# The second feed-forward product by Strassen's seven block products, in groups of 256 tokens

## The diff under test

The third stage now works on pairs of chunks, `m` from 0 to 15: 256 tokens by 1024 outputs, four output tiles. The features and the weights are each taken as 2x2 blocks, and seven products of 16 matmuls (`cprod`) stand for eight. The sums of weight blocks T1 to T4 are made once: T1 and T2 on GpSimd, T3 and T4 on VectorE. The sums of feature blocks S1 to S4 are made for each `m`: S1 and S2 on VectorE, S3 and S4 on GpSimd (all four on VectorE for the first `m`). ScalarE copies a partial result from bank to bank, or to SBUF, three times per `m`; VectorE adds two partial results per `m`. `h_s` lies by token pairs, so that one feature load is 1 MB contiguous in 8 KB per partition, and a store of features writes runs of 1 KB in place of 2 KB. Five counts, gate and product stay as they were for each output tile. The last tile is not split any more.

```diff
...
-    h_s = nc.dram_tensor("h_s", [NS, P, NFT * SW], BF16, kind="Internal").ap()
+    h_s = nc.dram_tensor("h_s", [NCH // 2, P, NFT * 2 * CH], BF16, kind="Internal").ap()
...
+    CPROD = {1: ("a", 1), 2: ("a", 2), 3: ("c", 3), 4: ("b", 4), 5: ("c", 5), 6: ("b", 6),
+             7: ("b", 7)}
+    NO = 4 * NM
+    OUTS = ((0, 0), (0, 1), (1, 1), (1, 0))
...
+    def tv(t, q):
+        return t[:, q * 4 * FH:(q + 1) * 4 * FH].rearrange("p (f x) -> p f x", x=FH)
+
+    def hv(m, r, c):
+
+        return HF[m % 2][c][:].rearrange("p (f x) -> p f x", x=2 * CH)[
+            :, :, r * CH:(r + 1) * CH]
+
+    def sv(t, m):
+        return t[m % 2][:].rearrange("p (f x) -> p f x", x=CH)
+
+    def cbanks(m):
+
+        return (2, 1, 4) if m % 2 == 0 else (3, 0, 5)
...
+        def cprod(m, p, lo=0, hi=16):
+
+            a, b, c = cbanks(m)
+            o = bank[{"a": a, "b": b, "c": c}[CPROD[p][0]]]
+            if p == 1 and lo == 0:
+                if m < 2:
+                    e.wait_ge(v_h11, NQ - 1 + m)
                 else:
-                    e.wait_ge(v_u12, NQ - 2 + n)
-            for ft in range(lo, hi):
-                if n % 8 == 0 and ft % 8 == 0:
-                    e.wait_ge(d_hf[s % 2][ft // 8], 16 * (s // 2 + 1))
-                if n == 0 and ft % 2 == 0:
-                    e.wait_ge(d_pj[ft // 2], 16)
-                m = e.matmul(bank[3 + n % 3], hcols(s, ft, t), pjcols(ft, d * FH, (d + 1) * FH),
-                             start=ft == 0, stop=ft == NFT - 1)
-            if hi == NFT:
-                m.then_inc(p_pj, 1)
-
-        def pjl(h):
-
-            if h == 0:
-                e.wait_ge(v_ac, 5 * (NL - 3) + 5)
-            for ft in range(NFT):
-                m = e.matmul(lbank(h)[:, 0:HW], hcols(NS - 1, ft, 3),
-                             pjcols(ft, FH + h * HW, FH + (h + 1) * HW),
-                             start=ft == 0, stop=ft == NFT - 1)
-            m.then_inc(p_pl, 1)
+                    e.wait_ge(v_ac, 5 * (4 * (m - 2)) + 5)
+                e.wait_ge(d_hf[m % 2][0], 16 * (m // 2 + 1))
+            if p == 2:
+                e.wait_ge(a_cf, m + 1)
+                e.wait_ge(d_hf[m % 2][1], 16 * (m // 2 + 1))
+            if p == 3:
+                e.wait_ge(a_c5, m + 1)
+                if m == 0:
+                    e.wait_ge(v_s0, 2)
+                else:
+                    e.wait_ge(g_s4, m)
+            if p == 4:
+                e.wait_ge(v_c22, m + 1)
+            if p == 5:
+                if m < 2:
+                    e.wait_ge(v_u12, NQ - 1 + m)
+                else:
+                    e.wait_ge(v_c12, m - 1)
+                e.wait_ge(v_s1, m + 1)
+            if p == 6:
+                e.wait_ge(a_cf, m + 1)
+                e.wait_ge(v_s2, m + 1)
+            if p == 7:
+                e.wait_ge(a_cu, m + 1)
+                if m == 0:
+                    e.wait_ge(v_s0, 1)
+                else:
+                    e.wait_ge(g_s3, m)
+            for i in range(lo, hi):
+                if m == 0:
+                    if p == 1 and i % 2 == 0:
+                        e.wait_ge(d_pj[i // 2], 16)
+                    if p in (2, 3) and i % 2 == 0:
+                        e.wait_ge(d_pj[8 + i // 2], 16)
+                    if p in (4, 5, 6, 7) and i % 4 == 0:
+                        e.wait_ge({4: v_t4, 5: g_t1, 6: g_t2, 7: v_t3}[p], i // 4 + 1)
+                w = {1: hv(m, 0, 0), 2: hv(m, 0, 1), 3: sv(S4, m), 4: hv(m, 1, 1),
+                     5: sv(S1, m), 6: sv(S2, m), 7: hv(m, 1, 0)}[p][:, i, :]
+                if p in (1, 2, 3, 7):
+                    x = pjv({1: 0, 2: 16, 3: 16, 7: 0}[p] + i, 1, {1: 0, 2: 0, 3: 1, 7: 1}[p])
+                    x = x[:, 0, :]
+                else:
+                    x = {4: T4, 5: T1, 6: T2}[p][:, i * FH:(i + 1) * FH]
+                k = e.matmul(o, w, x, start=p in (1, 5) and i == 0, stop=i == 15,
+                             skip_group_check=True)
+            if hi == 16:
+                k.then_inc(p_m[p], 1)
...
-        pjs(0, 0, 8)
+        cprod(0, 1, 0, 8)
         prod(NQ - 1, 4)
-        pjs(0, 8)
+        cprod(0, 1, 8, 16)
+        cprod(0, 5)
+        cprod(0, 2)
+        cprod(0, 3)
         wom(0)
-        for n in range(1, NL):
-            pjs(n)
-            wom(n)
-        for h in range(2):
-            pjl(h)
-        wom(NL)
+        cprod(0, 6)
+        wom(1)
+        wom(2)
+        cprod(0, 7)
+        for m in range(1, NM):
+            cprod(m, 1)
+            cprod(m - 1, 4)
+            wom(4 * m - 1)
+            cprod(m, 5)
+            wom(4 * m)
+            cprod(m, 2)
+            cprod(m, 6)
+            wom(4 * m + 1)
+            cprod(m, 3)
+            wom(4 * m + 2)
+            cprod(m, 7)
+        wom(NO - 1)
+        cprod(NM - 1, 4)
...
+        cfork(0)
+        c5copy(0)
+        cucopy(0)
+        tanh(0)
+        tanh(1)
+        for m in range(1, NM):
+            cfork(m)
+            tanh(4 * m - 2)
+            c5copy(m)
+            tanh(4 * m - 1)
+            tanh(4 * m)
+            cucopy(m)
+            tanh(4 * m + 1)
+        tanh(NO - 2)
+        tanh(NO - 1)
...
+        def s1(m):
+            for c in range(2):
+                e.wait_ge(d_hf[m % 2][c], 16 * (m // 2 + 1))
+            if m == 0:
+                e.wait_ge(p_m[4], NQ - 8)
+            elif m == 1:
+                e.wait_ge(p_m[4], NQ)
             else:
+                e.wait_ge(p_m[5], NQ + m - 1)
+            e.tensor_tensor(out=sv(S1, m), in0=hv(m, 1, 0), in1=hv(m, 1, 1), op=ALU.add
+                            ).then_inc(v_s1, 1)
+
+        def s2(m):
+            e.wait_ge(v_s1, m + 1)
+            if m >= 2:
+                e.wait_ge(p_m[6], NQ + m - 1)
+            if m >= 3:
+                e.wait_ge(g_s4, m - 2)
+            e.tensor_tensor(out=sv(S2, m), in0=sv(S1, m), in1=hv(m, 0, 0), op=ALU.subtract
+                            ).then_inc(v_s2, 1)
+
+        def s3(m):
+            e.tensor_tensor(out=hv(m, 1, 0), in0=hv(m, 0, 0), in1=hv(m, 1, 0),
+                            op=ALU.subtract).then_inc(v_s0, 1)
+
+        def s4(m):
+            e.wait_ge(v_s2, m + 1)
+            e.tensor_tensor(out=sv(S4, m), in0=hv(m, 0, 1), in1=sv(S2, m), op=ALU.subtract
+                            ).then_inc(v_s0, 1)
+
+        def t3(q):
+            e.wait_ge(g_t1, q + 1)
+            for j in range(8 + 2 * q, 10 + 2 * q):
+                e.wait_ge(d_pj[j], 16)
+            e.tensor_tensor(out=pjv(4 * q, 4, 1), in0=pjv(16 + 4 * q, 4, 1),
+                            in1=pjv(4 * q, 4, 1), op=ALU.subtract).then_inc(v_t3, 1)
+
+        def t4(q):
+            e.wait_ge(g_t2, q + 1)
+            e.wait_ge(p_m[4], NQ)
+            e.tensor_tensor(out=tv(T4, q), in0=pjv(16 + 4 * q, 4, 0), in1=tv(T2, q),
+                            op=ALU.subtract).then_inc(v_t4, 1)
...
+            if n >= NQ - 4:
+                (s1, s2, s3, s4)[n - NQ + 4](0)
...
+        for q in range(4):
+            t3(q)
+        counts(0)
+        t4(0)
+        t4(1)
+        fin(0)
+        t4(2)
+        t4(3)
+        c12(0)
+        counts(1)
+        for m in range(1, NM):
+            c22(m - 1)
+            s1(m)
+            fin(4 * m - 3)
+            counts(4 * m - 2)
+            s2(m)
+            fin(4 * m - 2)
+            counts(4 * m - 1)
+            fin(4 * m - 1)
+            counts(4 * m)
+            fin(4 * m)
+            c12(m)
+            counts(4 * m + 1)
+        c22(NM - 1)
+        fin(NO - 3)
+        for n in (NO - 2, NO - 1):
+            counts(n)
+            fin(n)
...
+        e.wait_ge(p_m[4], NQ - 5)
+        for q in range(4):
+            t1(q)
+        e.wait_ge(p_m[4], NQ - 2)
+        for i in range(2):
+            wload(wo, wo_d, i * 2048, (i + 1) * 2048, d_wt["wo"][i])
+        for q in range(4):
+            t2(q)
+        addx(0)
+        for m in range(1, NM):
+            s3(m)
+            addx(4 * m - 3)
+            s4(m)
+            addx(4 * m - 2)
+            addx(4 * m - 1)
+            addx(4 * m)
+        for n in range(NO - 3, NO):
+            addx(n)
...
+        def hput(n, g):
+
+            k, j = quad(n)
+            lo = 4 * k + 2 * g
+            e.dma_start(out=h_s[lo:lo + 2, :, j * FH:(j + 1) * FH].rearrange("q p x -> p q x"),
+                        in_=HS[n % 3][:, 2 * g * FH:2 * (g + 1) * FH].rearrange(
+                            "p (q x) -> p q x", q=2)).then_inc(d_hs[n % 3], 16)
...
```

More of the change, by code:

```diff
@@ L146, in build_program @@
[L146 to L150, removed]
+    NM = NCH // 2
+    HBLK = 16 * 2 * CH
+    c_f1, c_f2 = [r_f1, r_f1 + 56 * KB], [r_m, r_m + 56 * KB]
+    PJ = [sb("pj_lo", 28 * D, BF16, c_f1), sb("pj_hi", 4 * D, BF16, a_sp)]
+    T1 = sb("T1", 16 * FH, BF16, c_f2)
@@ new lines, in build_program @@
+    T2 = sb("T2", 16 * FH, BF16, c_f2)
+    wo = sb("wo_sb", 4 * D, BF16, c_f2)
+    T4 = sb("T4", 16 * FH, BF16, c_f2)
+    HF, S1, S2, S4 = [], [], [], []
+    for i, lo in enumerate((r_x0, r_w)):
```

(249 more changed lines are left out.)

41 lines of the change are left out of this document (8 added, 33 removed).

## What the kernel has to compute

```python
xn = layernorm(x)                                   # x: (8, 4096, 1024)
q, k = elu(xn @ W_Q.T) + 1, elu(xn @ W_K.T) + 1     # 8 heads of 64
v = xn @ W_V.T
S = gamma * S + outer(k_t, v_t); z = gamma * z + k_t         # over the tokens
s = ((S q_t) / (z . q_t + eps) * sigmoid(xn @ W_g.T + b)) @ W_O.T
h = square(relu(xn @ W_fc.T))                       # 4096 features
y = h @ W_proj.T                                    # back to 1024
# five steps of a neuron with leak 0.9 and threshold 1: the mean spike count,
# a function of y alone, which steps up at the five values THS
out = x + s * silu(spikes(y) / 5)
```

## Where the time went without the edit

| what | value |
|---|---|
| time, median of 3 runs | 1202.48 us (1201.35 to 1203.46) |
| time of the profiled execution | 1199.69 us |
| its span, slowest core | 1198.2 us (all cores 1192.1 to 1198.2) |
| TensorE (PE) busy | 1155.3 us, 96% |
| VectorE (DVE) busy | 824.0 us, 69% |
| ScalarE (ACT) busy | 415.7 us, 35% |
| GpSimd (POOL) busy | 226.4 us, 19% |
| chain of waits that ended last, by engine | PE 87%, DMA 5%, DVE 4% |

### Its profile

The page is one execution under the profiler, slowest core; times in us unless marked ns, Lnnn a source line. Parts: engine busy times, 40 slices in busy tenths (PEclk is TensorE's granted clock), DMA queues, the critical chain, the costliest instruction groups (busy, mean ns, idle before and its releaser), DMA issues.

```text
span 1198.2 us, 18706 instructions; the slowest of 8 cores (1192.1 to 1198.2 us)
## 1 busy us (share of the span) xinstructions
PE 1155.3 (96%) x6318; PEld 556.0 (46%) x6434; DVE 824.0 (69%) x1309; ACT 415.7 (35%) x704; POOL 226.4 (19%) x295
## 2 busy tenths in 40 slices
PE   4999999999899999999999989999999999999997
PEld 3555555555444444444444434444444444444444
DVE  4478888778876878766767556666666666666666
ACT  3777676653344444444444400000000000000000
POOL 3254554432100000000000001111111111111111
PEclk9999999999999999999999999999999999999999
DMA  9898776440467825577575982534444352626221
GB/s 166 220 195 194 175 171 154 124 126 15 158 137 180 201 99 176 157 162 210 129 206 120 245 276 75 174 123 143 156 125 169 99 188 73 226 71 226 67 60 62
DMA packets 96719, 180.68 MB, mean 151 GB/s; under 512 B 32369, under 2 KB 49138, under 8 KB 89458
## 3 DMA queue, kind: packets, MB, share of 16 engines
q1 hardware_dynamic: 84000, 157.45, 41.5%
q0 software_dynamic: 12480, 22.02, 12.8%
q10 hardware_dynamic: 146, 0.00, 0.0%
HBM read 132.25 MB, written 62.91 MB: 163 GB/s over the span
## 4 chain that ended last, share of the span: by engine, by line
PE 87%; DMA 5%; DVE 4%; issue 2%; ACT 1%; POOL 0%; SPq 0%; DVEq 0%; ACTq 0%; POOLq 0%
PE pb L456 36%; PE pb L429 26%; PE pb L319 13%; PE pb L483 4%; PE pb L332 4%; DMA h_s<-HS 3%; DMA wk_sb<-wk 1%; PE pb L347 1%; PE pb L368 1%; DMA XB<-x_tok 1%; PE pb L339 1%; PE pb L379 1%; PE pb L386 1%; DVE U L898 0%; DVE AT L824 0%
## 5 line engine op out<-in xcount | busy, mean ns | idle before, releaser
L456 PE MATMUL pb<-pj,HF 128*128 128x512 bf16 x1977 | 444.1, 380 | 5.5 <-DVE HS L889 3.5
L429 PE MATMUL pb<-XS,fc 128*128 128x512 bf16 x1754 | 388.4, 380 | 6.0 <-ACT pb L678 2.6
L456 PEld LDWEIGHTS pb<-pj,HF 128*128 128x128 bf16 x2016 | 197.1, 98 | 242.5 <-issue 5.1
L429 PEld LDWEIGHTS pb<-XS,fc 128*128 128x128 bf16 x1792 | 173.9, 98 | 213.4 <-issue 6.9
L707 ACT ACTIVATE TG<-AC 128x512 bf16<-128x512 bf16 x63 | 39.7, 630 | 451.3 <-DVE AC L927 451.3
L927 DVE SCALAR_TENSOR_TENSOR AC<-pb,AC 128x512 bf16<-128x512 f32 x252 | 174.2, 691 | 8.6
L1178 POOL TENSOR_TENSOR OT<-OT,XO 128x512 f32<-128x512 f32 x63 | 79.6, 1263 | 448.5 <-DVE OT L942 448.5
L923 DVE TENSOR_SCALAR AC<-pb 128x512 bf16<-128x512 f32 x63 | 43.6, 691 | 123.9 <-PE pb L456 123.9
L889 DVE TENSOR_TENSOR HS<-R,pb 128x512 bf16<-128x512 bf16 x64 | 44.0, 687 | 65.8 <-ACT R L695 53.8
L678 ACT ACTIVATE pb<-pb 128x512 f32<-128x512 f32 x64 | 37.2, 582 | 125.1 <-PE pb L429 118.8
L934 DVE SCALAR_TENSOR_TENSOR GG<-TG,AC 128x512 bf16<-128x512 bf16 x63 | 43.6, 693 | 43.8 <-ACT TG L707 43.8
(11 more groups left out here) (95 smaller groups left out, 1117.2 us busy)
## 6 DMA issues: line engine op xcount, KB each, us to landing
h_s<-HS SPq DMA_DIRECT2D x128, 256.0 KB, 5.2
HF<-h_s SPq DMA_DIRECT2D x32, 1024.0 KB, 12.8
XB<-x_tok SPq DMA_DIRECT2D x32, 512.0 KB, 5.4
XS<-xr_s SPq DMA_DIRECT2D x16, 1024.0 KB, 9.7
XO<-x_tok SPq DMA_DIRECT2D x64, 256.0 KB, 3.4
out<-OT SPq DMA_DIRECT2D x63, 256.0 KB, 2.3
xr_s<-XR SPq DMA_DIRECT2D x8, 1024.0 KB, 6.3
fc<-fc POOLq DMA_DIRECT2D x16, 512.0 KB, 8.7
```

The costliest lines, as they stand in the source:

```text
L429: m = e.matmul(b, w[:, dk * P:(dk + 1) * P], x[:, dk * SW:(dk + 1) * SW], start=p in (1, 5) and dk == 0, stop=dk == 3, skip_group_check=True)
L456: m = e.matmul(bank[3 + n % 3], hcols(s, ft, t), pjcols(ft, d * FH, (d + 1) * FH), start=ft == 0, stop=ft == NFT - 1)
```

## On the chip

New time over old: 1.0188, so slower.

The changed kernel took 1225.51 us, median of 4 runs (1223.07 to 1227.11), against 1202.61 us of the kernel before: a ratio of 1.0188, 95% interval 1.0168 to 1.0208. It is slower by some 23 us, although TensorE has 256 matmuls less to make.

What follows compares the result with a forecast made beforehand. TensorE was taken to bound the stage: 1202.5 - 55.2 for matmuls saved + 6.5 at the end + 2 at the start gave 1156, less part of the shorter wait: 1155 us, range 1146 to 1172.

Steps and rivals of the forecast that it cites:

- Matmuls saved: Third stage: matmuls per pair fall from 144 to 128, 31.1 to 27.6 us; over 16 pairs 256 matmuls or 55.2 us less.
- Every product's input ready 1.5 us or more ahead: Third stage, by the lists' order: inputs of all products come at least 1.5 us early, so TensorE still bounds it.
- VectorE's load: Third stage, per pair: VectorE's operations and some 2 us of waits for tanh take 25.5 of 27.6 us.
- The start of the stage: Third stage's start: T2, T3, T4 and first counts share VectorE and GpSimd, 2 us net; the 3.5 us wait may shrink.
- The end: After TensorE's last matmul: VectorE's list, then addition and store, about 12.7 us where 6.2 us followed before, 6.5 us more.
- The way to slower that the prediction named: Block sums on GpSimd and VectorE disturb each other, 1 KB stores delay second stage: 31.5 us per pair, 1217 us; slower 0.03.

## Looking back

### Why the prediction was wrong

The prediction was 1155 us; the kernel took 1225.5 us, against 1202.6 us before. The main cause is that sums of blocks on GpSimd hold up VectorE operations that take all their operands from SBUF, and TensorE then waits for VectorE. With both places mended (the third tile's sum written to PSUM instead of SBUF, and the weight sums T1 and T2 made on VectorE instead of GpSimd) the same block products took 1156.46 us, 69 us less.

- **Matmuls saved: right in its size.** 128 matmuls per pair of chunks instead of 144, 27.6 us instead of 31.1 us. With the third tile's sum in PSUM a pair took 27.75 us in the mean.
- **Every product's input ready 1.5 us or more ahead, so that TensorE still bounds the stage: the step that failed.** It put VectorE's operations beside GpSimd's with the durations that each had alone. In the changed kernel the first threshold count of each pair's third output tile, which lies in SBUF, took 3.42 us instead of 0.43 us, ending just after the 4.38 us sum of feature blocks S3 on GpSimd, and the four counts behind it 0.95 us more than undisturbed. Nearly 4 us of delay met a margin of under 2 us, and the recurrent layer's output product, which needs a bank that VectorE had still to read, waited 2.04 us in 13 of 15 pairs and 4.35 and 2.39 us in the other two. With only the tile's home moved to PSUM, beside the same S3, the count took 0.68 us and the kernel 1177.48 us, 48 us less; with S3 cut to a sixteenth and the tile left in SBUF the kernel took 1174.60 us. VectorE's load, 25.5 of 27.6 us in the forecast, was not too much: with the tile in PSUM VectorE kept up at 27.75 us per pair.
- **The clock was not in the sum.** In the 4.32 us behind such a wait the granted clock was 0.50 or 0.60 in nine of 15 pairs, and 1.00 in six: where it fell, it cost 1.7 us or so on top of the wait. Waits (2.2 us) and slower matmuls (some 1.3 us) made a pair 31.11 us in the mean, by chance what four tiles took before.
- **The start of the stage: 2 us net forecast, some 20 us measured.** The squarings of the last features took up to 12.53 us instead of 0.68 us beside T1 and T2 on GpSimd, and TensorE waited 9.78, 3.87 and 0.67 us. With T1 and T2 on VectorE the kernel took 1207.31 us, 18.2 us less, though VectorE had 9.7 us more to do, and the stage was 0.9 us behind the kernel before at the same place instead of 20.4 us (slowest core of each profile). The forecast's 2 us were for sums and counts that share the engines; that a sum on GpSimd would hold squarings of the stage before was not in it.
- **The end: right in kind, short in size.** Forecast 12.7 us after TensorE's last matmul, 6.5 us more than before; measured 15.1 us, 8.9 us more. From the end of product 7 of the last pair, VectorE's list took 14.3 us instead of 13.5 us, one of its counts being held by an addition on GpSimd, and the addition and store behind it 5.2 us instead of 3.5 us.
- **The way to slower that the prediction named** was that sums of blocks on GpSimd and VectorE disturb each other, at 31.5 us per pair and 1217 us in all. For the pairs it is what came: a pair took 31.1 us. But it got 3 chances in 100, and no more than 2 us for the start of the stage. Its other half, stores in runs of 1 KB holding up the second stage, did not come: a 256 KB store landed in 4.3 us in the median, before in 5.2 us.

The sum of the parts, from the traces of the slowest cores: -55 us for the matmuls, +52 us lost in the pairs (15 x 3.5 us), +20 us at the start and +9 us at the end make +26 us, and the two profiled spans differ by 26.6 us (1198.2 and 1224.8 us). The medians of all runs differ by 22.9 us.

The Trainium skill, page "SBUF — State Buffer", section "Who interferes with whom", says that a VectorE instruction with two inputs in SBUF contends with a GpSimd instruction that reads SBUF, that `tensor_scalar` in a two-port mode does too, and that the one that comes second waits for the other's whole instruction. The traces agree on who is held: the squarings have two SBUF inputs (0.68 us alone, 4.54 and 12.53 us beside GpSimd), the count from SBUF is a `tensor_scalar` (0.43 us alone, 3.42 us), and the counts of a tile in PSUM were not touched (0.68 us beside a sum on GpSimd). The squaring of 12.53 us waited longer than one instruction: three sums on GpSimd went ahead of it.

### What to carry to other kernels

Before work is put on GpSimd because it idles, list VectorE's operations that will run beside it, by where their operands lie: those fed from SBUF alone took as long as GpSimd's operation here, in one case as long as three of them, and those with an input in PSUM kept their time. A list of 92% load with a margin of under 2 us ahead of TensorE did not bear one hold of nearly 4 us, and nine of 15 holes were paid again by slower matmuls behind them. The remedy can be as small as the home of one tile: PSUM instead of SBUF gave back 48 us, though the operation on it is slower there (0.68 us against 0.43 us).
